# Sorted attention edges: 640 consecutive edges to a partition, q and sums carried from chunk to chunk, row ends joined by one-hot products

**Profile.** The page is one execution under the profiler, slowest core; times in us unless marked ns, Lnnn a source line. Parts: engine busy times, 40 slices in busy tenths (PEclk is TensorE's granted clock), DMA queues, the critical chain, the costliest instruction groups (busy, mean ns, idle before and its releaser), DMA issues.

```text
span 2557.3 us, 33957 instructions
## 1 busy us (share of the span) xinstructions
PE 1163.6 (45%) x12439; PEld 981.5 (38%) x12439; DVE 1877.1 (73%) x3127; ACT 681.3 (27%) x696; POOL 1716.6 (67%) x1690
## 2 busy tenths in 40 slices
PE   4652000001011000000104499588988989989486
PEld 2221000001001000000003255378988988889466
DVE  8887678998779989886307500158989988989556
ACT  1110004344435444443201011222222222222221
POOL 0005777777777777777777577777777777777370
PEclk9775555555555555555555555579999999999657
DMA  9502113333233333334321707112222222222101
GB/s 341 191 1 69 48 36 130 104 99 101 83 102 100 101 101 101 103 100 135 85 50 37 89 7 193 24 13 39 30 38 30 26 38 30 27 38 26 30 10 34
DMA packets 138178, 187.94 MB, mean 73 GB/s; under 512 B 77629, under 2 KB 96255, under 8 KB 131439
## 3 DMA queue, kind: packets, MB, share of 16 engines
q1 hardware_dynamic: 83958, 122.34, 14.7%
q0 software_dynamic: 54080, 63.61, 14.5%
HBM read 98.53 MB, written 87.32 MB: 73 GB/s over the span
## 4 chain that ended last, share of the span: by engine, by line
POOL 40%; DVE 29%; issue 16%; PE 12%; DMA 1%; ACT 1%; DVEq 1%; POOLq 0%; SPq 0%; ACTq 0%
POOL arena L751 36%; DVE arena L1391 13%; DVE arena L1394 9%; PE psum L1077 5%; DVE arena L2007 3%; POOL d_adseed L841 2%; DVE arena L1956 2%; PE psum L1038 2%; PE psum L1050 2%; POOL d_qseed L775 2%; PE psum L1124 1%; PE psum L1155 1%; DMA arena<-in_x 1%; DVE arena L1941 0%; PE psum L927 0%
## 5 line engine op out<-in xcount | busy, mean ns | idle before, releaser
L1391 DVE TENSOR_TENSOR arena<-arena 128x512 f32<-128x512 f32 (+17 forms) x1331 | 766.3, 615 | 214.6 <-DMA arena<-d_ac,arena 65.8
L751 POOL DMA_INDIRECT arena<-in_kv,arena x640 | 662.0, 1034 | 195.1 <-issue 195.1
L751 POOL DMA_INDIRECT arena<-d_h,arena x668 | 643.3, 963 | 203.6 <-issue 203.6
L1077 PE MATMUL psum<-arena 128*128 128x128 bf16 x10080 | 607.8, 224 | 28.7 <-issue 10.6
L1077 PEld LDWEIGHTS psum<-arena 128*128 128x128 bf16 x10080 | 597.3, 100 | 32.5 <-issue 28.2
L874 PE MATMUL psum<-arena 128*128 128x128 f32 (+3 forms) x402 | 92.0, 399 | 1027.5 <-DVEq L1467 800.6
L874 PEld LDWEIGHTS psum<-arena 128*128 128x128 f32 (+3 forms) x402 | 70.6, 207 | 1050.0 <-DVEq L1467 815.7
L1394 DVE TENSOR_SCALAR arena<-arena 128x512 bf16<-128x512 f16 (+8 forms) x1067 | 332.5, 372 | 35.1 <-DVE arena L2007 11.0
L1391 DVE TENSOR_TENSOR arena<-psum,arena 128x512 f32<-128x512 f32 (+2 forms) x179 | 141.9, 800 | 220.9 <-PE psum L1038 202.6
L751 POOL DMA_INDIRECT arena<-d_adst,arena x40 | 54.4, 1360 | 222.3 <-DVEq L1638 210.4
L1038 PEld LDWEIGHTS psum<-arena 128*128 128x128 f32 x512 | 113.7, 328 | 146.9 <-issue 110.5
(11 more groups left out here) (189 smaller groups left out, 1488.5 us busy)
## 6 DMA issues: line engine op xcount, KB each, us to landing
d_gs<-arena SPq DMA_DIRECT2D x32, 768.0 KB, 3.4
d_as<-arena SPq DMA_DIRECT2D x20, 1152.0 KB, 4.5
d_qseed<-arena SPq DMA_DIRECT2D x5, 4096.0 KB, 31.4
arena<-d_qseed SPq DMA_DIRECT2D x20, 1024.0 KB, 5.1
arena<-d_h,arena POOLq DMA_INDIRECT x668
arena<-in_kv,arena POOLq DMA_INDIRECT x640, 2.6
d_adseed<-arena SPq DMA_DIRECT2D x1, 4096.0 KB, 29.2
arena<-in_w_blocks SPq DMA_DIRECT2D x1, 2304.0 KB, 20.9
```

What stands on the lines that cost most here:

```text
L751: return pool.indirect_dma_start(out, None, table, bass.IndirectOffsetOnAxis(index[:, t:t + 1], 0))
L1077: last = nc.tensor.matmul(ps[2 + turn_of(b, m)][:, k * PICK_W:(k + 1) * PICK_W], pick_hot[m // 2 % 2][t][:, (m % 2 * BATCH + k) * P:(m % 2 ...
L1391: return V.tensor_tensor(o, a_, b_, op)
```

**Old kernel.**

| | us |
|---|---|
| median of 3 runs | 2560.63 (2559.0 to 2561.45) |
| the profiled execution's own time | 2559.14 |
| its span in the profile | 2557.3 |
| busy: VectorE (DVE) | 1877.1 (73%) |
| busy: GpSimd (POOL) | 1716.6 (67%) |
| busy: TensorE (PE) | 1163.6 (45%) |
| busy: ScalarE (ACT) | 681.3 (27%) |
| chain that ended last, share by engine | POOL 40%, DVE 29%, issue 16%, PE 12% |

**Computes.**

```python
qf = q.reshape(-1, 8, 8); kf = k.reshape(-1, 8, 8); vf = v.reshape(-1, 8, 8)
src_idx, dst_idx = edge_index[0], edge_index[1]
score = jnp.clip(jnp.sum(kf[src_idx] * qf[dst_idx], axis=-1, keepdims=True) / sqrt(8), -5.0, 5.0)
score = jnp.exp(score)
wV = jax.ops.segment_sum(vf[src_idx] * score, dst_idx, num_segments=num_seg)
Z = jax.ops.segment_sum(score, dst_idx, num_segments=num_seg)
x = wV / (Z + 1e-06)                      # added to the tokens
# then: layer norm, GAT scores over 262,144 edges + self loops, top 2 of 4 experts, gelu FFN
```

**Modification.** A partition now owns positions p·640 to p·640 + 639 of the sorted list, and chunk c is columns 32c to 32c + 31 of every row. The edge lists are read where they were sorted, without a copy through DRAM. The last q and the last sums of a chunk pass to the next by a flag (`chunk_cont`) on VectorE; only the first q of each row is gathered. The gathers of k and v are written out for all chunks, those of chunk 0 ahead of the search's and the first 12 of chunk 1 behind it. The ends of the 128 rows that run on into a node's edges of the next row are added by products of a one-hot matrix with the row ends (64 products of 128x128 by 128x72 in 12 groups), which take the place of `d_ac` and its gathers. The core of the diff, with the q and sum carries, the joining and the order on GpSimd:

```diff
-            seed_v = d_qseed.rearrange("(c p j) f -> c p j f", p=P, j=A_RUN)
-            out_v = d_as.rearrange("(c p j) f -> c p j f", p=P, j=A_RUN)
+            seed_v = d_qseed.rearrange("(p c j) f -> c p j f", p=P, j=A_RUN)
+            out_v = d_as.rearrange("(p c j) f -> c p j f", p=P, j=A_RUN)
...
-            sp.wait_ge(cont_out, 16)
-            sp.dma_start(a_tail, d_as.rearrange("(c p j) f -> j p c f", p=P, j=A_RUN)[A_RUN - 1]).then_inc(a_tail_in, 16)
-            sp.dma_start(a_cont[0:A_F, :], d_acont[0:A_RUNS].partition_broadcast(A_F)).then_inc(a_tail_in, 16)
-            sp.wait_ge(a_car_taken, 5)
-            sp.dma_start(d_ac.rearrange("(c p) f -> p c f", p=P), a_car).then_inc(a_car_out, 16)
-            sp.wait_ge(a_car_out, 16)
+            sp.wait_ge(a_joined, len(JOIN_GROUPS))
...
+            def a_gather(c, lo=0, hi=A_RUN):
+                for j in range(lo, hi):
+                    gather_rows(kv[c % 2][:, j, :], io["kv"], a_src, c * A_RUN + j).then_inc(kv_in[c % 2], 16)
+            pool.wait_ge(a_list_set, 1)
+            a_gather(0)
             pool.wait_ge(run_set, 1)
-            pool.wait_ge(a_list_out, 48)
+            pool.wait_ge(a_list_out, 16)
...
-            pool.wait_ge(a_idx_in[0], 48)
-            a_gather(0)
+            a_gather(1, 0, FILL)
...
             pool.wait_ge(q_out, 32)
-            a_gather_first(0)
-            pool.wait_ge(a_idx_in[1], 48)
-            a_gather(1)
-            a_gather_first(1)
-            with pool.Fori(1, A_CHUNKS // 2) as it:
-                for b in range(2):
-                    pool.wait_ge(a_idx_in[b], it * 48 + 48)
-                    pool.wait_ge(a_used, it * 2 + (b - 1))
-                    pool.sem_inc(waits_carried, 1)
-                    a_gather(b)
-                    a_gather_first(b)
+            gather_rows(q_carry, d_q, q_head, 0).then_inc(q_first_in, 16)
+            a_gather(1, FILL)
+            for c in range(2, A_CHUNKS):
+                pool.wait_ge(a_used, c - 1)
+                a_gather(c)
...
-            for t in range(A_NEAR):
-                gather_rows(a_end[:, t, :], d_as, a_nodes.pos, t).then_inc(a_ends_in, 16)
-            pool.wait_ge(a_car_out, 16)
             for n, piece in enumerate(A_PIECES):
                 for t in tiles_of(piece, A_NEAR):
-                    gather_rows(a_before[:, t, :], d_ac, a_nodes.cidx, t).then_inc(a_before_in[n], 16)
+                    gather_rows(a_end[:, t, :], d_as, a_nodes.pos, t).then_inc(a_end_in[n], 16)
             with pool.If(n_far >= 1):
                 for t in range(A_NEAR, NT):
                     gather_rows(a_end[:, t, :], d_as, a_nodes.pos, t).then_inc(far_ends_in, 16)
-                    gather_rows(a_before[:, t, :], d_ac, a_nodes.cidx, t).then_inc(far_ends_in, 16)
...
+            def join():
+                for n, (lo, hi) in enumerate(JOIN_GROUPS):
+                    pe.wait_ge(join_set, 1 + lo // (NT // 2))
+                    if n >= 4:
+                        pe.wait_ge(a_before_set, n - 3)
+                    for t in range(lo, hi):
+                        last = nc.tensor.matmul(ps[4 + n % 4][:, (t - lo) * A_F:(t - lo + 1) * A_F], join_hot[:, t, :], a_tails, start=True, stop=True)
+                    last.then_inc(a_joined, 1)
...
+            def far_edges():
+                step(ts(far_edge, a_dst, float(TOKENS), ALU.is_lt))
+                step(V.scalar_tensor_tensor(far_edge, a_dst, float(A_NEAR * P), far_edge, ALU.is_ge, ALU.mult))
+                step(V.tensor_reduce(ln_sum[:, 1:2], far_edge, AX_X, ALU.add))
+                step(V.tensor_copy(ln_sum[:, 0:1], a_dst[:, 0:1]))
+                dve.sem_inc(head_set, 1)
+            def row_ends():
+                heads, tails = a_dst.rearrange("p (c j) -> p c j", j=A_RUN)[:, 1:, 0], a_dst.rearrange("p (c j) -> p c j", j=A_RUN)[:, :-1, A_RUN - 1]
+                tt(chunk_cont[:, 1:], heads, tails, ALU.is_equal)
+                ts(q_head, a_dst[:, 0:1], float(TOKENS - 1), ALU.min)
+                step(V.tensor_copy(tail_node, a_dst[:, A_W - 1:]))
+                dve.wait_ge(head_shifted, 1)
+                step(V.tensor_copy(far_count, ps[2][:, 129:130]))
+                dve.sem_inc(far_set, 1)
+                step(tt(tail_link, tail_node, ps[2][:, 128:129], ALU.is_equal))
+                step(V.scalar_tensor_tensor(tail_node, tail_node, 1.0, tail_link, ALU.add, ALU.mult))
+                step(V.scalar_tensor_tensor(tail_node, tail_node, -1.0, node[:, 0:1], ALU.add, ALU.add))
+                step(ts(join_at, node, -1.0, ALU.mult, tail_node, ALU.add))
...
             def lay(c):
-                dve.wait_ge(a_idx_in[c % 2], c // 2 * 48 + 48)
-                d_ = a_didx[c % 2]
-                tt(a_nst[:, 1:], d_[:, 1:], d_[:, :-1], ALU.is_equal).then_inc(a_flags, 1)
+                d_ = a_dst[:, c * A_RUN:(c + 1) * A_RUN]
+                tt(a_nst[:, 1:], d_[:, 1:], d_[:, :-1], ALU.is_equal)
+                at_head = q_fm.rearrange("p (f j) -> p f j", j=A_RUN)[:, :, 0]
+                if c == 0:
+                    dve.wait_ge(q_first_in, 16)
+                    V.tensor_copy(at_head, q_carry).then_inc(a_flags, 1)
+                else:
+                    dve.wait_ge(a_seed_in[c % 2], c // 2 * 16 + 16)
+                    V.scalar_tensor_tensor(at_head, q_carry, chunk_cont[:, c:c + 1], q_seed[c % 2][:, 0, :], ALU.mult, ALU.add).then_inc(a_flags, 1)
...
                     step(V.tensor_tensor_scan(q_edge, a_go, q_fm[:, at], 0.0, ALU.mult, ALU.add))
+                    if c < A_CHUNKS - 1:
+                        V.tensor_copy(q_carry[:, half * HALF_F:(half + 1) * HALF_F], q_edge.rearrange("p (f j) -> p f j", j=A_RUN)[:, :, A_RUN - 1])
                     step(tt(a_prod[:, at], q_edge, a_prod[:, at], ALU.mult))
...
                 if c >= 1:
+                    msg, total = (x.rearrange("p (f j) -> p f j", j=A_RUN) for x in (a_msg, a_sum))
+                    step(V.scalar_tensor_tensor(msg[:, :, 0], total[:, :, A_RUN - 1], chunk_cont[:, c:c + 1], msg[:, :, 0], ALU.mult, ALU.add))
                     dve.wait_ge(a_rows_set, c)
...
+            def join_one_hots(half):
+                dve.wait_ge(a_used, A_CHUNKS - 1 + half)
+                for lo in range(half * NT // 2, (half + 1) * NT // 2, 16):
+                    ins = tt(join_hot[:, lo:lo + 16], bc(join_at[:, lo:lo + 16, None], [P, 16, P]), bc(iota[:, None, :], [P, 16, P]), ALU.is_equal)
+                step(ins)
+            def join():
+                step(V.tensor_copy(a_tails, a_sum.rearrange("p (f j) -> p f j", j=A_RUN)[:, :, A_RUN - 1]))
+                dve.sem_inc(join_set, 1)
...
+                    if (what, arg) == ("lay", A_CHUNKS - 1):
+                        join_one_hots(0)
...
             def normalized(lo, hi, step):
                 end_, before_ = a_end[:, lo:hi], a_before[:, lo:hi]
                 n_ = hi - lo
-                tt(before_, before_, bc(a_nodes.carried[:, lo:hi, None], [P, n_, A_F]), ALU.mult)
                 step(tt(end_, end_, bc(a_nodes.has[:, lo:hi, None], [P, n_, A_F]), ALU.mult))
                 step(tt(end_, end_, before_, ALU.add))
```

More of the change, by code:

```diff
@@ L48 @@
 A_USED = A_CHUNKS * P * A_RUN
-A_RUNS = A_CHUNKS * P
+assert A_CHUNKS * A_RUN == A_W
 G_EDGES = 262144
@@ L80 @@
 FAR = float(1 << 20)
-C_IDENT, C_TRIU, C_SHIFT, C_WRAP, C_PAIR, C_IOTA, C_NODE, C_TOGGLE = (0, 128, 256, 384, 512, 640, 768, 832)
-C_COLS = 840
+C_IDENT, C_TRIU, C_SHIFT, C_WRAP, C_PAIR, C_IOTA, C_NODE, C_TOGGLE, C_NEXT = (0, 128, 256, 384, 512, 640, 768, 832, 840)
+C_COLS = 968
 def shape_constants():
@@ L93, in shape_constants @@
     c[P - 1, C_WRAP] = 1.0
+    c[p[1:], C_NEXT + p[:-1]] = 1.0
     c[:, C_PAIR:C_PAIR + P] = 0.5 * (p[:, None] // 2 == p[None, :] // 2)
@@ L180 @@
 ROW_MERGE = 10
+FILL = 12
 BOTH, LOW, HIGH = range(3)
@@ L204 @@
 COST = {"stage": lambda *_: 2.4, "toggle": lambda *_: 1.3, "enter": lambda *_: 2.6, "group": lambda g, cross: 1.4 * cross + 0.7}
-FIRST_CHUNK, SORT_EACH, LAY_TAKES, WEIGH_TAKES, TAILS_AFTER, CARRIES_AFTER = 60.0, 22.0, 9.0, 1.0, 4.0, 10.0
+FIRST_CHUNK, SORT_EACH, LAY_TAKES, WEIGH_TAKES = 60.0, 22.0, 9.0, 1.0
 def interleaved():
@@ L230, in interleaved @@
     assert not steps and order.index(("sorted", None)) < order.index(("lay", A_CHUNKS - 1))
-    return order + [("tails", None), ("carries", None)]
+    return order + [("join", None)]
 SORT_AND_ATTEND = interleaved()
 A_PIECES = ((0, NT // 8), (NT // 8, NT // 16 * 5), (NT // 16 * 5, NT // 2))
+JOIN_GROUPS = tuple((lo, lo + (hi_ - lo_) // 2) for lo_, hi_ in A_PIECES for half in (0, NT // 2)
+                    for lo in (half + lo_, half + (lo_ + hi_) // 2))
+JOIN_EACH = len(JOIN_GROUPS) // len(A_PIECES)
 FINISH_ORDER = ((0, 0), (0, 1), (0, 2), (0, 3), (1, 0), (1, 1), (1, 2), (2, 0), (1, 3), (2, 1), (2, 2), (2, 3))
@@ L249, in dram @@
             return nc.dram_tensor(name, shape, dt, kind=kind).ap()
-        d_asrc = dram("d_asrc", (P * A_W,), I32)
         d_adst = dram("d_adst", (P * A_W,), I32)
```

(128 more changed lines are left out.)

21 lines of the change are left out of this document (removed).

**Forecast.** The prediction took GpSimd's gathers to bound the kernel through the attention, VectorE close behind. 2560.6 - 91 + 8 gave about 2477 us, and small normalization savings made it 2475 us, range 2450 to 2505.

**After the run.** Run time went down by 3.1%.

The kernel after takes 2480.03 us (median, 2479.1 to 2482.25) against 2559.82 us for the kernel before: ratio 0.9688, 95% interval 0.9675 to 0.9701, so 79.8 us less. The prediction's 2475 us and its range of 2450 to 2505 us hold it. The profiled spans are 2557.3 and 2477.7 us.

The account below looks back on a forecast made before the run.

Parts of the forecast that it names:

- That GpSimd sets the time: Through the attention GpSimd's gathers bound the kernel, one about every 1.25 us without a pause, with VectorE close behind.
- The 40 gathers of carried sums: At the row sums after the attention, these gathers go, replaced by one-hot products on TensorE: -57.4 us.
- 20 gathers of q become one: In the attention, the gathers of each chunk's first q shrink to a single one: about -24 us.
- The earlier start: At the attention's opening, GpSimd can begin at the list, 206.89, and no longer at 217.00: -10 us.
- That GpSimd would wait for VectorE at first: In the first attention chunks, a later sort and four small VectorE operations a chunk make GpSimd wait: 5 to 15, +8 us.
- The small savings in the normalization: In the normalization, small savings bring the forecast from about 2477 us to 2475 us.
- The graph stage behind: The later stages, after the attention and row sums, keep their lengths and shift whole.
- The way to slower: VectorE becomes the bound throughout, 48 us a chunk, row ends some 95 us later: about 2598 us; slower had chance 0.04.

**Why the prediction was right, and where it was not.**

The prediction forecast about 85.6 us less: 91.4 us of gains, 8 us given back and some 2 us of small savings. Measured were 79.8 us less. The runs named below were made on a chip where the kernel before took 2558.45 us and the kernel after would take 2478.6 us by its ratio; differences from that are good to about 5 us.

The main cause is that GpSimd's stream of indirect gathers, about 1.25 us for each, has no gap from the sorted attention list to the graph stage, and the change takes 59 gathers out of it and starts it earlier. That stretch became 65.0 us shorter (1154.83 us from first gather to the second part of the graph's search before, 1089.81 us after) and starts 10.7 us earlier: 75.8 of the 79.6 us by which the profiled span fell.

- **That GpSimd sets the time: right.** Between 381 and 1240 us of the kernel after it waited for nothing but its own issue, 0.3 us at a time. With 18 gathers of q put back and nothing else changed the kernel took 2501.96 us, 23.4 us more. The chain that ended last is 66% VectorE in the profile after, and this run refutes the reading that VectorE sets the time.
- **The 40 gathers of carried sums, -57.4 us: right.** From the first gather of the row sums to the next search gather it is 112.35 us before and 55.61 us after, -56.7 us. With 40 gathers put back there the kernel took 2529.46 us, 50.9 us more; the rest of the 56.7 is that gathers of this stretch beside VectorE's work took longer, 12.2 us beyond 0.945 us each for the 80 before and 5.6 us for the 40 after. The one-hot products in their place held nothing up: the last of their results was copied by 1256.7 us, and VectorE, waiting for the gathered sums, began at 1263.12.
- **20 gathers of q become one, -24 us: right.** With 18 of them put back the first gather of the graph's search came 23.3 us later, 1.29 us for each.
- **The earlier start, -10 us: right.** It moved by 10.7 us. With the old order on GpSimd (the search's gathers first, the chunks behind them) the kernel took 2489.25 us, 10.7 us more, and the stream started 9.1 us later. In the profiled execution of that run only 5.4 us were left at the end, so how much of the earlier start reaches the end is known to a few us only.
- **That GpSimd would wait for VectorE at first, 5 to 15 us, entered as +8 us: wrong.** The step was that a sort begun some 30 us later and four more small operations a chunk would let VectorE fall behind. The sort did begin later, at 321.03 against 293.24 us, but GpSimd never waited. Before, a buffer of k and v was free at least 24.1 us ahead of its next filling; the new order used this margin up but for 2.2 us at the closest (chunk 11), and with the old order 20.5 us were left, while VectorE idled 20.0 us for the first q. So the delay came, and the margin, which the step had left out, took it up; the step missed by a few us.
- **What gave time back instead** was missing from the sum: with VectorE's added operations the gathers became longer. Beyond 0.945 us each they took 68.8 us in the attention, against 55.0 before, +13.8 us; with the operations that carry q and sums left out it was 57.3 us and the kernel took 2468.43 us, 10.2 us less. About 3 us of these 11.5 lie on gathers beside the operations, about 8 us on others, which fall worse on the sort's passes; why they do is not shown. The 32 gathers of the search behind took 43.4 us against 39.9, +3.4 us, with the last chunks and the one-hot tables beside them. The gathers of sums and those of the opening took back 6.7 and 1.7 us of such lengthening, so that 8.8 us net were lost. That this is near the 8 us of the wrong step is chance, and the forecast time owes part of its closeness to it.
- **The small savings in the normalization, -2 us: not found.** From the second part of the graph's search to the reading of its list it is 64.5 us in both kernels.
- **The graph stage behind** was to keep its length, and became 3.9 us shorter (1121.0 us from the reading of the graph's list to the end, 1117.1 after). 3.2 us of this lies in the last two of the stretches compared: 1.4 us from the end of the main loop to the gathers of the graph's sums, 1.8 us behind those gathers, where the granted TensorE clock was 0.83 against 0.80. No run was made on it.
- **The way to slower,** VectorE as the bound at 48 us a chunk, did not come: a chunk took 815.9 / 597 x 32 = 43.7 us, and it was GpSimd's. With 2.2 us of margin left it was less far off than the time suggests.

Of the lengthening the Trainium skill says, in "SBUF — State Buffer", section "Who interferes with whom", that a VectorE instruction with two SBUF inputs contends with a GpSimd instruction that reads SBUF. By that rule, the traces agree: the operation that carries q and the sort's passes read two operands from SBUF, a gather reads its indices there, and gathers across them took up to 2.36 us in place of 0.94, while the 38 gathers beside a copy that reads PSUM took 0.94 to 0.95 us. No run here shows that a shared port is the cause.

**What to carry to other kernels.**

Where one engine issues without a gap, count its instructions: each one put back in cost its full length here (18 for 23.4 us, 40 for 50.9 us), while 28 us of delay on the busier-looking VectorE cost nothing. Then look at how long the buffers had been free when that engine filled them again, for this is what the other engines can still lose: it went from 24.1 to 2.2 us here, so the next gathers taken out, or the next work given to VectorE, may well bring VectorE's bound. Take the engine with no wait of its own for the bound, and not the one to which the chain of releases leads; putting a few idle instructions back on it is a quick proof. When work moves from that engine to another that shares its memory, price what the new instructions do to the old engine's remaining ones too, also to those that they do not touch.

**What the runs showed of the hardware.**

With four VectorE instructions of 0.2 to 0.4 us added to a chunk, 597 gathers of GpSimd took 815.9 us, and 804.4 us without them; about 3 us of this lie on gathers that overlap them. A gather that takes 0.94 us by itself took 1.97 us where two VectorE operations with both inputs in SBUF followed each other, and 5.86 us (from 237.96 us of the kernel after) where it began with a pass over 128x4096 that took 4.42 us. Beside copies of 0.19 us that read PSUM it took 0.94 to 0.95 us. The gathers are no longer for being written out one after the other than in a loop: 0.94 us and 0.30 us of issue in both kernels.
